# A graph attention kernel: the slots' weights in a PSUM bank, and one bank for three turned tiles

### What does this kernel compute?

```python
x = x + gnn(layernorm(x), stack([src, dst]), edge_attr_18, ...)

# gnn: n = 3125, e = 50000, H = 16, D = 8, DIM = 256; s = src, t = dst
q, k, v = split(x @ Wqkv + bqkv)
qe = q[s] * SCALE + edge_attr @ Wq_rpe + bq_rpe
ke = k[t] + edge_attr @ Wk_rpe + bk_rpe
compat = einsum('ehd,ehd->eh', qe, ke)
ex = exp(compat - segment_max(compat, s)[s])
attn = ex / (segment_sum(ex, s)[s] + 1e-16)
out = segment_sum(v[t] * attn[..., None], s)      # 256 wide

x = x + mixture_of_experts(layernorm(x))
```

### Which lines change?

The exponential of the shifted scores is written twice: into a PSUM bank (bank 1), in two halves used by turns, and into the last column of the tile that the sums read. VectorE's multiplication reads the weights from the bank. Bank 1 held the turned edge records; they now lie in bank 0 beside the turned one-hot, and the flags of new nodes move to that bank's last quarter. ScalarE waits for the turned records before it copies the turned one-hot. The sums wait for both exponentials.

```diff
+        def weights(k):
+            return bank[1][:, (k % 2) * G * H:(k % 2 + 1) * G * H].rearrange("p (j h) -> p j h", h=H)
...
                 V.tensor_tensor(wv[k % 2][:, :, :, 0:DV],
                                 kv[k][:, :, KW:KV].rearrange("p j (h d) -> p j h d", d=DV),
-                                wv[k % 2][:, :, :, DV:DVA].to_broadcast([P, G, H, DV]), ALU.mult).then_inc(S["w_ready"], 1)
+                                weights(k).unsqueeze(3).to_broadcast([P, G, H, DV]), ALU.mult).then_inc(S["w_ready"], 1)
...
             def turned(g, k):
                 act.wait_ge(S["tr_s"], g + 1)
+                act.wait_ge(S["tr_ea"], g + 1)
                 ge(act, S["qk_done"], g - 1)
                 A.activation(ohT[k % 2][:, :], bank[0][:, :].bitcast(BF16)[:, 0:P], ACT.Copy).then_inc(S["oht_copied"], 1)
-                act.wait_ge(S["tr_ea"], g + 1)
-                A.activation(eaT[k % 2][:, :], bank[1][0:STK, :].bitcast(BF16)[:, 0:GS], ACT.Copy).then_inc(S["eat_copied"], 1)
+                A.activation(eaT[k % 2][:, :], bank[0][0:STK, :].bitcast(BF16)[:, P:P + GS], ACT.Copy).then_inc(S["eat_copied"], 1)
...
-                A.activation(pen[k][:, 0:P], bank[0][0:H, 256:256 + P], ACT.Copy, scale=LOW).then_inc(S["pen_ready"], 1)
+                A.activation(pen[k][:, 0:P], bank[0][0:H, 384:384 + P], ACT.Copy, scale=LOW).then_inc(S["pen_ready"], 1)
...
-                A.activation(wv[k % 2][:, :, :, DV], diff[k % 2][:, :, :], ACT.Exp).then_inc(S["w_exp"], 1)
+                A.activation(weights(k), diff[k % 2][:, :, :], ACT.Exp).then_inc(S["w_exp"], 1)
+                A.activation(wv[k % 2][:, :, :, DV], diff[k % 2][:, :, :], ACT.Exp).then_inc(S["w_beside"], 1)
...
-                T.matmul(bank[0][0:H, 256:256 + P], new[k][:, :].to_broadcast([P, H]), identb[:, :],
+                T.matmul(bank[0][0:H, 384:384 + P], new[k][:, :].to_broadcast([P, H]), identb[:, :],
...
-                    mm = T.transpose(bank[1][0:STK, :].bitcast(BF16)[:, j * P:(j + 1) * P], rec[k][:, j, F_EA:RW].bitcast(BF16),
+                    mm = T.transpose(bank[0][0:STK, :].bitcast(BF16)[:, (1 + j) * P:(2 + j) * P], rec[k][:, j, F_EA:RW].bitcast(BF16),
...
             def segment_sums(g, k):
                 pe.wait_ge(S["w_ready"], g + 1)
+                pe.wait_ge(S["w_beside"], g + 1)
```

More of the change, by code:

```diff
@@ L339, in gnn_ffn @@
             e3_ready qk_chain qkp1 qkp2 qkp3 qk_done ke_ready prod_done c_ready ct_done fw_ready sm_ready smt_done
-            diff_ready w_exp w_ready seg_done m_saved u_copied u_stored parts_read lasts_read mended mend_turned
+            diff_ready w_exp w_beside w_ready seg_done m_saved u_copied u_stored parts_read lasts_read mended mend_turned
             mend_exp mend_summed mend_done init_ready ex_w ex_small rowc token_no den prep prep_act
```

### What does the profiler show before the change?

One profiled execution on the slowest core, in us unless ns is written; L12 is line 12 of the kernel. 1 busy time (PEld: TensorE's weight loads), 2 busy tenths in 40 slices (PEclk: granted clock), 3 DMA queues, 4 the chain that ended last, 5 costly groups with the idle time before them and its releaser, 6 DMA issues.

```text
span 1788.0 us, 36081 instructions
## 1 busy us (share of the span) xinstructions
PE 1347.8 (75%) x8040; PEld 1023.4 (57%) x8041; DVE 1054.7 (59%) x3549; ACT 656.1 (37%) x2155; POOL 1034.9 (58%) x1031
## 2 busy tenths in 40 slices
PE   5857787877777568888889889997672529999990
PEld 5735666665566446666666666775451525666660
DVE  6566666666666546666767667775453643444444
ACT  4412223222222145555555555554331313222220
POOL 1057777777777767777777777777440461212210
PEclk9967556566666679999999999999796559999995
DMA  9921111111111178888788888889984131111116
GB/s 255 382 82 38 38 37 38 45 39 37 38 38 37 43 210 253 245 245 250 230 228 249 230 241 250 249 249 178 162 140 168 66 120 49 59 53 59 56 48 224
DMA packets 186766, 252.93 MB, mean 141 GB/s; under 512 B 65654, under 2 KB 148348, under 8 KB 186328
## 3 DMA queue, kind: packets, MB, share of 16 engines
q0 software_dynamic: 49552, 139.31, 28.6%
q1 hardware_dynamic: 137160, 113.09, 20.6%
HBM read 177.61 MB, written 74.66 MB: 141 GB/s over the span
## 4 chain that ended last, share of the span: by engine, by line
POOL 29%; issue 19%; PE 18%; DMA 16%; DVE 8%; SPq 6%; ACT 2%; DVEq 0%; ACTq 0%; POOLq 0%
POOL kv L615 17%; POOL sorted_edges L600 11%; PE bank L1663 6%; DMA node_sums<-sums 5%; PE bank L1679 5%; DMA kv<-kv_table,rec 5%; DMA sorted_edges<-recb,pos 3%; SPq L426 3%; DVE same L783 2%; PE bank L1671 1%; DMA acc<-expert_results 1%; POOL routed_rows L645 1%; ACT recb L1245 1%; SPq L437 1%; PE bank L1652 1%
## 5 line engine op out<-in xcount | busy, mean ns | idle before, releaser
L615 POOL DMA_INDIRECT kv<-kv_table,rec x492 | 518.0, 1053 | 178.1 <-issue 141.4
L600 POOL DMA_INDIRECT sorted_edges<-recb,pos x392 | 398.5, 1017 | 217.1 <-issue 115.7
L1570 PE MATMUL bank<-wv,ohw 128*128 128x272 f32 x984 | 252.2, 400 | 12.1 <-ACT sums L1320 11.9
L1570 PEld LDWEIGHTS bank<-wv,ohw 128*128 128x128 f32 x984 | 182.0, 195 | 46.9 <-issue 13.6
L651 POOL DMA_INDIRECT expert_results<-yt,dest x57 | 54.6, 958 | 224.4 <-DVE yt L1166 224.4
L1543 PE MATMUL bank<-Wrpe,eaT 116*128 116x256 bf16 x492 | 100.1, 287 | 86.2 <-DMA kv<-kv_table,rec 65.8
L930 DVE TENSOR_TENSOR wv<-kv,wv 128x1024 f32<-128x1024 f32 x123 | 149.7, 1217 | 22.7 <-ACT wv L1312 22.6
L914 DVE TENSOR_TENSOR_SCAN fw<-pen,bank 16x128 f32<-16x128 f32 x123 | 50.0, 407 | 148.5 <-PE bank L1556 146.8
L1483 PEld LDWEIGHTS bank<-cnt,loBT 128*128 128x128 f32 x784 | 129.7, 258 | 9.3 <-issue 9.1
L1483 PE MATMUL bank<-cnt,loBT 128*128 128x25 f32 x784 | 133.7, 326 | 0.8 <-issue 0.5
L1305 ACT ACTIVATE ke<-bank 128x256 f32<-128x256 f32 x246 | 80.8, 380 | 135.5 <-PE bank L1549 135.4
(11 more groups left out here) (256 smaller groups left out, 2719.7 us busy)
## 6 DMA issues: line engine op xcount, KB each, us to landing
sorted_edges<-padrec SPq DMA_DIRECT2D x41, 360.0 KB
rec<-sorted_edges SPq DMA_DIRECT2D x123, 120.0 KB
node_sums<-sums SPq DMA_DIRECT2D x123, 119.0 KB
qw<-q_table SPq DMA_DIRECT2D x123, 96.0 KB
kv<-kv_table,rec POOLq DMA_INDIRECT x492
xt<-routed_rows SPq DMA_DIRECT2D x57, 129.0 KB, 2.1
acc<-expert_results SPq DMA_DIRECT2D x5, 1280.0 KB, 6.2
sorted_edges<-recb,pos POOLq DMA_INDIRECT x392
```

The costliest lines, as they stand in the source:

```text
L600: nc.gpsimd.indirect_dma_start(rec_dram, bass.IndirectOffsetOnAxis(pos[k][:, j:j + 1], 0), recb[k][:, j, :], None).then_inc(S[f"scat{k}"], 16)
L615: nc.gpsimd.indirect_dma_start(kv[k][:, j, :], None, kv_dram, bass.IndirectOffsetOnAxis(rec[k][:, j, F_T:F_T + 1].bitcast(I32), 0)).then_i ...
L1570: mm = T.matmul(bank[2][:, 0:AW], oh32[k][:, :], wv[k % 2][:, j, :, :].rearrange("p h d -> p (h d)"), start=(j == 0), stop=(j == G - 1))
```

### What were the times without the change?

| what | value |
|---|---|
| time, median of 3 runs | 1798.6 us (1798.23 to 1798.76) |
| time of the profiled execution | 1789.75 us |
| span of its profile | 1788.0 us |
| mean granted TensorE clock | 0.819 |
| TensorE busy | 1347.8 us (75%) |
| VectorE busy | 1054.7 us (59%) |
| GpSimd busy | 1034.9 us (58%) |
| ScalarE busy | 656.1 us (37%) |
| chain that ended last: GpSimd, issue, TensorE, DMA | 29%, 19%, 18%, 16% |
| of it, the gathers of keys and values (L615) | 17% |

### What was expected?

The prediction took GpSimd's back-to-back gathers to bound the attention stage. Of 51 us of lost gather time it took 45 us as arriving, which gave 1754 us, with a range of 1740 to 1778 us.

### Faster or slower?

The edit saved 2.7% of the run time.

The changed kernel took 1753.39 us (1746.75 to 1757.7) against 1798.68 us (1798.23 to 1803.53) before: a ratio of 0.9729, 95% interval 0.9698 to 0.976. That is 45.3 us less.

The account below looks back on a forecast made before the run.

Parts of the forecast that it names:

- The main cause: Attention stage: VectorE's weighting with both inputs in SBUF holds GpSimd off until it ends; one input in a bank removes this.
- GpSimd sets the pace: Attention stage: gathers run back to back, 199 of 200 us from 820 us; TensorE next, 4.54 us a group against 5.0.
- The gathers' time lost: Attention stage: gathers' mean falls from 1.053 to 0.95 us over 492 gathers, 51 us of the chain.
- an estimate from evenly spread starts: Forecast for half the weighting from SBUF: gather loss goes with the square of the multiplication's length, 10 us.
- The added work is free: Attention stage: ScalarE has slack for an exponential of some 0.3 us per group; the later one-hot copy is needed only next step.
- the two reasons given: Attention stage: TensorE's 4.54 us a group, more at low clock in the first 200 us, and slow landings leave 45 of 51 us.

### Why was the prediction right, and where it was not?

**The main cause.** Before, GpSimd could not get on with a gather that it started while VectorE was weighting the values with both inputs in SBUF. With one input in a PSUM bank it can. Before, 119 of the 492 gathers started while a weighting ran, and together they took 51.6 us more than at the median gather's 0.946 us; after, 110 started inside one and not one was longer than 0.951 us. With the change kept but for that operand, read from SBUF again (and the order of the two exponentials with it), the kernel took 1.0037 of the time of before (1.0003 to 1.0071) instead of 0.9729, and the gathers took 520.5 us instead of 467.3 us. With half of the multiplication on two SBUF inputs, 20.8 us of gather time and 13.7 us of the whole came back, against the same split with both halves from the bank.

**GpSimd sets the pace: right for most of the stage.** The forecast read the gathers as back to back, 199 of 200 us from 820 us on. The outcome bears it out: 50.7 us less on GpSimd brought a median 45.3 us less in all, while VectorE's own work stayed as long (1210 ns a weighting, 1217 before). In the chain of waits its share fell from 29% to 18% and TensorE's rose from 18% to 29%, but the gathers still run back to back: in the 200 us from 820 us, 159 gathers were busy 149.16 us, and with 0.30 us ahead of each that is 197 us. A group takes 5.0 us there, just above the 4.54 us in which TensorE was seen to repeat one, so the two are near a tie (TensorE was busy 93.73 of the 100 us from 1000 us on, 90.39 before), and a further gain on GpSimd alone is bounded by that.

**The gathers' time lost, 492 x (1.053 - 0.95) = 51 us: right.** The gathers' mean came out at 0.950 us and the sum 50.7 us lower. It could be read off one pair of rows before: a gather that started inside a two-input multiplication took 1.73 us, and one that started inside a multiplication with a bank operand 0.95 us. The size of the term came from the mean against the undisturbed gather, not from a guess of how often they meet; the run with half of the multiplication in SBUF shows why: an estimate from evenly spread starts gave 10 us, and 20.8 us were measured. That the trouble was the weighting and not another instruction was read off that one pair; the counts by gather bear it out, with 51.6 of the 52.6 us that all gathers together took above 0.946 us each.

The Trainium skill, "SBUF — State Buffer", section "SBUF: two separate sides", says that VectorE and GpSimd share a pair of ports as an exclusive lock, taken by a VectorE operation with two SBUF inputs against a GpSimd operation that reads SBUF. The gather takes its row numbers from an SBUF tile, and the traces agree for a gather that starts inside the multiplication: 1.73 us with two SBUF inputs, 0.95 us with one.

**The added work is free: right within what can be measured.** The shared bank alone came to 1.0006 (0.9981 to 1.0031) and the second exponential alone to 0.9989 (0.9967 to 1.001). ScalarE, busy for 37% of the span, grew by 10.7 us in all, which is 0.09 us a group and not the 0.3 us forecast, as the second exponential starts 0.17 us after the first and runs beside its end.

**Why 6 us of the 51 do not arrive: of the two reasons given, one was seen.** The forecast took them off for TensorE, above all at its low clock in the first 200 us, and for waits for slow landings. The first was not seen: in the 200 us from 620 us 150 gathers ran instead of 135, at a granted clock of 0.91 against 0.88, and they ran back to back from the first one on (142.75 us busy and 0.30 us ahead of each, in the 188 us from 631.8 us). What took part back was the stage's end, and there it was mostly landings. By the 441st of the 492 gathers the kernel was 42.0 us ahead of before; at the last one it was 34.1 us ahead. From 1190 us on, the gathers waited 29.9 us for their groups' loads instead of 23.8 us, and 8.8 us for the weighting to free a buffer, which did not happen before; that is 14.9 of the 15.9 us by which the idle time ahead of gathers grew. Why loads and stores land slowly there stays open. The profiled executions differ by 37.2 us and the medians by 45.3 us, since the profiled execution of before, at 1789.75 us, lay 9 us below its median; so the amount that did not arrive is known to no better than some 10 us.

**The range** of 1740 to 1778 us held. That 1754 us lay 0.6 us from the median is in part luck, as single runs of the changed kernel spread from 1746.75 to 1757.7 us.

### What carries over to other kernels?

When GpSimd starts indirect transfers back to back, look at the transfers whose duration is far from the median and see which VectorE instruction they started in; mean less median, times their count, is the most that moving one operand can win while GpSimd sets the pace (here 492 x (1.053 - 0.946) = 53 us, of which 45 us came). Then look for the other VectorE instructions with two inputs in SBUF: a scan of 0.41 us still lengthened 15 gathers here. An operand can be small (here 64 weights for 1024 products per partition): it is where it lies that counts, so writing it twice, once to a bank, can pay even at an extra instruction on an engine with idle time. Find the bank by putting tiles together that the same pair of engines writes and reads in turn, and check that their copies end well ahead of their use.

### What did the runs show of the hardware that was not expected?

The holding off is lopsided and depends on who starts first. The timeline of before, a gather that starts 0.05 us ahead of a two-input weighting:

```profile
1100.70 0.95 POOL L615 DMA_INDIRECT kv<-kv_table,rec  x1 [0.30 <-issue]
...
1100.75 1.21 DVE L930 TENSOR_TENSOR wv<-kv,wv 128x1024 f32<-128x1024 f32 x1
```

The two run beside each other and neither is longer: 0.95 and 1.21 us. VectorE's two-input multiplications took 1.215 us in the median and at most 1.279 us over the stage. Four of the 123 took over 1.26 us, and in each of these a gather started 0.01 to 0.02 us after the multiplication; the gather then took 0.95 us, and it was VectorE that lost 0.05 to 0.06 us. A gather that started 0.03 us after the multiplication was held, and took 2.00 us, the longest of all. The Trainium skill, "SBUF — State Buffer", section "SBUF: two separate sides", has the first to start hold the pair for its whole instruction while the other fully blocks. Here that holds for the multiplication against a gather that starts later, and not for the gather against the multiplication. A held gather ended 0.81 us after the multiplication did, both in the trace of before (804.33 + 1.22 to 804.63 + 1.73) and with half of the multiplication from SBUF (878.26 + 0.69 to 878.36 + 1.40), that is, 0.14 us sooner than a whole gather takes. Over all 94 gathers held by a weighting before, it was 0.81 to 0.83 us. In keeping with this, a gather that started in the multiplication's last 0.14 us was not lengthened.
